# Eight transformer-like macro blocks on one core: splitting steps moved from VectorE, two banks for late expert layers, last maxima by halves, fillers, a new order

**Trace summary.** How to read it: one execution, slowest core, us unless ns; L and a number is a source line. 1 busy time by engine, 2 the same in 40 slices (tenths; PEclk the granted TensorE clock), 3 DMA queues, 4 the chain that set the end, 5 groups by cost and what they waited for, 6 DMA issues and landing times.

```text
span 3051.5 us, 30205 instructions
## 1 busy us (share of the span) xinstructions
PE 2483.4 (81%) x8456; PEld 873.8 (29%) x8498; DVE 2444.5 (80%) x3541; ACT 1701.9 (56%) x2836; POOL 1644.4 (54%) x1305
## 2 busy tenths in 40 slices
PE   3577675788788977999878878898788888988987
PEld 1122222223233232223332323222232323233222
DVE  2388889899989998989899999999998978256261
ACT  2556544765565737584746658385646463643533
POOL 2167676585844866376737776377646751121102
PEclk7699887889799988798979989998899989999978
DMA  2033232233322323133312323133323321121111
GB/s 89 25 104 98 83 110 85 68 97 103 105 76 66 115 91 104 46 102 95 121 53 93 112 92 112 64 108 106 103 80 95 104 77 39 50 73 57 50 33 42
DMA packets 161048, 253.92 MB, mean 83 GB/s; under 512 B 20336, under 2 KB 58864, under 8 KB 160624
## 3 DMA queue, kind: packets, MB, share of 16 engines
q1 hardware_dynamic: 160880, 251.98, 26.1%
HBM read 233.81 MB, written 16.52 MB: 82 GB/s over the span
## 4 chain that ended last, share of the span: by engine, by line
DVE 34%; PE 24%; issue 15%; ACT 14%; POOL 10%; DMA 3%; another core or an unknown queue 0%; DVEq 0%; SPq 0%; POOLq 0%; ACTq 0%
PE ps L509 24%; DVE nmx L1180 8%; DVE rh L1262 8%; POOL rb L1627 4%; ACT ps L1572 3%; ACT tN L1518 2%; ACT L1309 2%; DVE xif L1248 2%; DVE rh L1268 2%; DMA cr<-shares 2%; POOL tF L1648 2%; DVE xib L1248 2%; POOL rh L1617 2%; POOL tF L1641 1%; DVE tF L1120 1%
## 5 line engine op out<-in xcount | busy, mean ns | idle before, releaser
L1262 DVE TENSOR_TENSOR_SCAN rh<-ps,rb 128x512 f32<-128x512 f32 x512 | 622.7, 1216 | 98.8 <-ACT ps L1572 85.2
L1180 DVE TENSOR_REDUCE nmx<-ps 128x1 f32<-128x512 f32 (+3 forms) x864 | 525.5, 658 | 51.4 <-remote 35.6
L1518 ACT ACTIVATE tN<-ps 128x512 f32<-128x512 f32 (+1 forms) x896 | 461.1, 563 | 145.8 <-PE ps L509 144.5
L1617 POOL TENSOR_TENSOR rh<-rh,cs 128x512 f32<-128x512 f32 x208 | 314.6, 1517 | 346.7 <-DVE rh L1262 345.8
L509 PE MATMUL ps<-tN,strip 128*64 128x512 f32 (+3 forms) x2048 | 483.2, 563 | 3.3 <-issue 2.1
L1627 POOL TENSOR_TENSOR rb<-duf,bs 128x512 f32<-128x512 f32 x256 | 387.1, 1527 | 116.4 <-DVE rh L1262 113.2
L1627 POOL TENSOR_TENSOR rb<-dub,bs 128x512 f32<-128x512 f32 x256 | 384.4, 1519 | 73.0 <-DVE rh L1262 70.3
L509 PE MATMUL ps<-hF,W 128*128 128x512 f32 x592 | 344.8, 666 | 75.6 <-DVE tF L1120 47.3
L509 PE MATMUL ps<-Ks,Qs 128*128 128x512 bf16 (+3 forms) x982 | 304.2, 377 | 49.1 <-DVE nmx L1180 32.8
L509 PE MATMUL ps<-tF,W 128*128 128x512 f32 x544 | 294.5, 634 | 31.2 <-POOL tF L1648 20.9
L1641 POOL TENSOR_TENSOR tF<-tF,cr 128x512 f32<-128x512 f32 x128 | 186.3, 1458 | 232.8 <-DVE tF L1124 147.7
(11 more groups left out here) (240 smaller groups left out, 3795.0 us busy)
## 6 DMA issues: line engine op xcount, KB each, us to landing
cr<-shares SPq DMA_DIRECT2D x256, 256.0 KB, 3.4
bs<-rowsf SPq DMA_DIRECT2D x128, 256.0 KB, 3.6
cs<-rowsf SPq DMA_DIRECT2D x128, 256.0 KB, 3.2
bs<-rowsb SPq DMA_DIRECT2D x128, 256.0 KB, 3.6
cs<-rowsb SPq DMA_DIRECT2D x128, 256.0 KB, 3.3
parts<-spl SPq DMA_DIRECT2D x32, 384.0 KB, 2.7
Qs<-parts SPq DMA_DIRECT2D x384, 32.0 KB
Ks<-parts SPq DMA_DIRECT2D x384, 32.0 KB
```

Source lines behind the costliest of these rows:

```text
L1180: red(nmx[:, 4 * qt + 2 * (i // 4) + a, i % 4:i % 4 + k], o[:, 0:k * nk].rearrange("p (k c) -> p k c", k=k), AX.X, ALU.max, negate=True).t ...
L1262: eng.tensor_tensor_scan(rh[n % NH][:, g, :], PS, rb[n % NBB][:, g, :], 0.0, ALU.mult, ALU.add).then_inc(s_h, 1)
L1518: act(tN[m % NP][:, a, 0:nq], PA[a][:, 0:nq], ACT.Exp).then_inc(s_ex, 1)
L1617: tt(h, h, cs[n % NB][:, :], ALU.mult).then_inc(s_cp, 1)
```

**Starting point.**

| | before |
|---|---|
| time, median of 3 | 3050.88 us (3049.23 to 3051.01) |
| profiled execution | 3053.32 us, span 3051.5 us |
| TensorE busy | 2483.4 us (81%) |
| VectorE busy | 2444.5 us (80%) |
| ScalarE busy | 1701.9 us (56%) |
| GpSimd busy | 1644.4 us (54%) |
| granted TensorE clock, mean | 0.89 |
| chain that ended last | VectorE 34%, TensorE 24%, issue 15%, ScalarE 14%, GpSimd 10%, DMA 3% |

**Task.**

```python
x = x + 0.5 * _L0_ffn_ref(_layernorm(x), ...)    # r, k, v gates
x = x + _L0_attn_ref(_layernorm(x), ...)         # rmsnorm, gated scan over 512 steps, 32 states
x = x + 0.5 * _L0_ffn_ref(_layernorm(x), ...)
x = x + 0.5 * _L1_ffn_ref(_layernorm(x), ...)    # router over 8 experts, capacity by a running count
x = x + _L1_attn_ref(_layernorm(x), ...)         # state space scans forward and backward, 256 x 16 states
x = x + 0.5 * _L1_ffn_ref(_layernorm(x), ...)
x = x + 0.5 * _L2_ffn_ref(_layernorm(x), ...)    # 16 experts of width 64, top 2, and a shared expert
x = x + _L2_attn_ref(_layernorm(x), ...)         # causal attention, 16 heads of 8
x = x + 0.5 * _L2_ffn_ref(_layernorm(x), ...)
x = x + 0.5 * _L3_ffn_ref(_layernorm(x), ...)    # 8 experts, top 2
x = x + _L3_attn_ref(_layernorm(x), ...)         # full attention, 16 heads of 8, q and k normed by head
x = x + 0.5 * _L3_ffn_ref(_layernorm(x), ...)
```

**Patch.**

- The splitting of queries and keys keeps the value in the PSUM bank `PL`. ScalarE copies a part out in bf16, and TensorE adds minus this part to the bank by a matmul with minus the identity (`lessb`); VectorE's subtractions are gone. The norm of the third attention layer writes its result to `PL`.
- The negated maximum has two parts in place of three. The router of the second layer writes its mask in bf16 at once, and `att0` takes both of its norms from one average of squares.
- In the last steps the `ffn2` jobs are `ffn2w`: gates and ups of the experts alternate between `PF[1]` and `PS`.
- The last attention's maxima (`halves`) use the banks `PS` and `PL`, and their parts are made and sent once for each half of the heads.
- From batch 5 on the second scores contract over all 128 rows in place of 50 of 64.
- In batch 0, three matmuls of the identity run after each step of the first layers on TensorE, into a bank that nothing else uses then.
- `ORDER` is rewritten for all engines (not shown).

```diff
-    "att0": chain("avg2 uzg U Z Y", "sq2 ln2 rs2 u z g ut dt na", "xn du scan hg y", "x", ln=LN1),
...
+    "att0": chain("uzg U Z Y", "u z g ut dt na", "xn h du scan hg y", "x", ln={"pe": "cen avg", "act": "hc sq ln ln2 rs2 rs"}),
...
+    "ffn2w": chain("lg G0 G1 U0 G2 T U1 " + " ".join(f"G{u + 1} D{u - 2} U{u}" for u in range(2, 8)) + " D6 U8 D7 D8",
+                   "ex si0 si1 cr " + numbered("si#", *"2345678"),
+                   ROUTER + "e2 mx2 eq2 v2 m2 mask2 both half c " + " ".join(f"sl{u} pr{u}" for u in range(9)) + " x",
+                   numbered("w#", *"12345678")),
...
-    "prep2": chain("q k v", "q k v s0q s1q s0k s1k", "d0q d1q d0k d1k", ln=LN1),
-    "prep3": chain("q k v bdq bdk", "q sqq k sqk v lnq rsq lnk rsk s0q s1q s0k s1k", "nq nk d0q d1q d0k d1k", ln=LN1),
-    "maxima": chain("T", "", "n0 n1 n2 n3 ct", ln={}),
+    "prep2": chain("q r0q r1q k r0k r1k v", "s0q s1q s2q s0k s1k s2k v", "", ln=LN1),
+    "prep3": chain("q k v bdq bdk r0q r1q r0k r1k", "q sqq k sqk v lnq rsq lnk rsk s0q s1q s2q s0k s1k s2k", "nq nk", ln=LN1),
+    "maxima": chain("T", "", "n0 n1 ct", ln={}),
+    "halves": chain("T0 T1", "", "n00 n10 ct0 n01 n11 ct1", ln={}),
...
+        LATE = [(B - 1, "a3")]
...
-                    jf[b, n] = Job(F, kind, b)
+                    jf[b, n] = Job(F, kind + "w" if kind == "ffn2" and k >= B else kind, b)
...
-                    ja[b, n], jx[b, n] = Job(A, "att", b), Job(X_, "maxima", b)
+                    ja[b, n], jx[b, n] = Job(A, "att", b), Job(X_, "halves" if (b, n) in LATE else "maxima", b)
...
+        def gates(j, u):
+            return PS if j.kind == "ffn2w" and u % 2 else PF[1]
...
+        FULL = 5
...
+        XB = [PS, PL]
...
+                    last = u - (2 if two else 1)
+                    if last >= 0:
+                        eng.wait_ge(*j.dve(f"pr{last}"))
+                    mm(gates(j, u), w("l2g", 128 * u - 128, 128 * u) if u else w("sg"), hF[:, :]).then_inc(*F.by_pe(j, f"G{u}"))
...
                 gate(0)
                 yield
+                if two:
+                    gate(1)
+                    yield
                 up(0)
                 yield
-                gate(1)
+                gate(2 if two else 1)
...
-                mm(PL, w(n + "q"), h).then_inc(*L.by_pe(j, "q"))
-                yield
-                eng.wait_ge(*j.act("sqq" if l3 else "q"))
-                mm(PL, w(n + "k"), h).then_inc(*L.by_pe(j, "k"))
-                yield
-                eng.wait_ge(*j.act("sqk" if l3 else "k"))
+
+                def rest(c, i):
+                    eng.wait_ge(*j.act(f"s{i}{c}"))
+                    mm(PL, lessb[:, :], spl["qk".index(c)][:, i, :], start=False, skip_group_check=True).then_inc(
+                        *L.by_pe(j, f"r{i}{c}"))
+
+                for c in "qk":
+                    if c == "k":
+                        eng.wait_ge(*j.act("sqq" if l3 else "s2q"))
+                    mm(PL, w(n + c), h).then_inc(*L.by_pe(j, c))
+                    yield
+                    if not l3:
+                        for i in range(2):
+                            rest(c, i)
+                            yield
+                eng.wait_ge(*j.act("sqk" if l3 else "s2k"))
...
+                    if late:
+                        if u >= len(XB):
+                            eng.wait_ge(s_red, tops_of(n) + u - len(XB) + 1)
...
+                    o, k = XB[u % len(XB)] if late else PA[bank_of(u)], len(pieces)
...
+                        cb = cbN[:, :, :, :].rearrange("p t k e -> p (t k e)")
+                        for i in range(NT):
+                            at = i * 32 + 16 * g
+                            t = eng.transpose(o[:, i * 128:(i + 1) * 128], cb[:, at:at + 16], identb[:, :])
+                        t.then_inc(*X_.by_pe(j, f"T{g}"))
+                        yield
+                if late:
+                    return
+                eng.wait_ge(*j.dve("n1"))
+                o, cb = PA[0][0:32, 0:256].bitcast(BF16), cbN[:, :, :, :].rearrange("p t k e -> p (t k e)")
                 for i in range(NT):
-                    t = eng.transpose(o[:, i * 128:(i + 1) * 128], cb[:, i * 48:(i + 1) * 48], identb[:, :])
...
+                    rows = slice(0, 128) if j.b >= FULL else slice(64 * a, 64 * a + 50)
...
                     for kt, c, nq in tiles:
-                        t = mm(PA[a][:, c:c + nq], Ks[64 * a:64 * a + 51, i, a, 128 * kt:128 * kt + 128],
-                               Qs[64 * a:64 * a + 51, i, T - nq:T], start=c == 0, skip_group_check=True)
+                        t = mm(PA[a][:, c:c + nq], Ks[rows, i, a, 128 * kt:128 * kt + 128],
+                               Qs[rows, i, T - nq:T], start=c == 0, skip_group_check=True)
...
+            def filled(units, n, bank):
+                for i, _ in enumerate(units):
+                    if i == 0:
+                        eng.wait_ge(s_set, SET["identb"])
+                    for _ in range(n):
+                        mm(bank, identb[:, :], identb[:, :].unsqueeze(1).broadcast_to([128, 4, 128]))
+                    yield
...
+                    yield from filled(units, 3, PO[:, 0, :]) if b == 0 and n in ("f0", "at", "f1", "l1") else units
...
                 eng.memset(hA[:, 0:PAD], 0.0).then_inc(s_set, 1)
+                ts(lessb[:, :], w("ident"), -1.0, None, ALU.mult)
...
                 yield from norm
-                yield from router(j, sm, A, 8, "rev8")
-                mask = sm.mask[:, :, 0:8]
-                eng.wait_ge(*j.dve("mask"))
-                cp(sm.mk[:, :, :], mask).then_inc(*k.by_dve(j, "mk"))
-                yield
+                yield from router(j, sm, A, 8, "rev8", mask=sm.mk[:, :, :])
...
-                    for c, q, r, sp in qk:
-                        eng.wait_ge(*j.act("rs" + c))
-                        stt(q, q, w("a3w" + c), r, ALU.mult, ALU.mult).then_inc(*L.by_dve(j, "n" + c))
-                        yield
-                for c, q, r, sp in qk:
-                    eng.wait_ge(*j.act("s0" + c))
-                    tt(q, q, sp[:, 0, :], ALU.subtract).then_inc(*L.by_dve(j, "d0" + c))
-                    yield
-                    eng.wait_ge(*j.act("s1" + c))
-                    tt(sp[:, 2, :], q, sp[:, 1, :], ALU.subtract).then_inc(*L.by_dve(j, "d1" + c))
-                    yield
+                    for i, c in enumerate("qk"):
+                        eng.wait_ge(*j.act("s2q" if i else "lnk"))
+                        stt(PL, tL[:, i, :], w("a3w" + c), tL[:, 2 + i, :], ALU.mult, ALU.mult).then_inc(*L.by_dve(j, "n" + c))
+                        yield
...
+            def small_parts(j, n, g):
+                def of(t):
+                    return t.rearrange("p (t x) e -> p t x e", t=NT)[:, :, 2 * g:2 * g + 2, :]
+                eng.wait_ge(s_red, tops_of(n) + 32 * (g + 1))
+                c, cb = of(nmx[:, :, :]), [of(cbN[:, :, k, :]) for k in range(2)]
+                cp(cb[0], c).then_inc(*X_.by_dve(j, f"n0{g}"))
+                yield
+                eng.wait_ge(*j.dve(f"n0{g}"))
+                tt(cb[1], c, cb[0], ALU.subtract).then_inc(*X_.by_dve(j, f"n1{g}"))
+                yield
+                eng.wait_ge(*j.pe(f"T{g}"))
+                cp(cTN[32 * g:32 * g + 16, :], (XB[0] if g else PA[0])[0:16, 0:256].bitcast(BF16)).then_inc(
+                    *X_.by_dve(j, f"ct{g}"))
+                yield
...
+                    if j.kind == "halves" and u % 32 == 31:
+                        yield from small_parts(j, n, u // 32)
+                if j.kind == "halves":
+                    return
...
-                tt(c, c, cb[0], ALU.subtract).then_inc(*X_.by_dve(j, "n1"))
-                yield
-                eng.wait_ge(*j.dve("n1"))
-                cp(cb[1], c).then_inc(*X_.by_dve(j, "n2"))
-                yield
-                eng.wait_ge(*j.dve("n2"))
-                tt(cb[2], c, cb[1], ALU.subtract).then_inc(*X_.by_dve(j, "n3"))
+                tt(cb[1], c, cb[0], ALU.subtract).then_inc(*X_.by_dve(j, "n1"))
                 yield
                 eng.wait_ge(*j.pe("T"))
-                cp(cTN[:, :], PA[0][0:48, 0:256].bitcast(BF16)).then_inc(*X_.by_dve(j, "ct"))
+                cp(cTN[0:32, :], PA[0][0:32, 0:256].bitcast(BF16)).then_inc(*X_.by_dve(j, "ct"))
...
-                yield from ln1(j, PL, hA[:, PAD:], rL)
-                eng.wait_ge(*j.dve("h"))
-                act(rL[:, :], hA[:, PAD:], ACT.Square).then_inc(*L.by_act(j, "sq2"))
-                yield
-                yield from root(j, Bk, Bk, e8, "avg2", "ln2", "rs2")
+                eng.wait_ge(*j.pe("cen"))
+                act(hA[:, PAD:], PL, ACT.Copy).then_inc(*L.by_act(j, "hc"))
+                yield
+                act(rL[:, :], PL, ACT.Square).then_inc(*L.by_act(j, "sq"))
+                yield
+                use(LE)
+                eng.wait_ge(*j.pe("avg"))
+                act(rL[:, :], PL, ACT.Ln, bias=e5).then_inc(*L.by_act(j, "ln"))
+                yield
+                use(LE)
```

(155 more changed lines are left out.)

224 lines of the change are left out of this document (98 added, 126 removed).

**Estimate beforehand.** VectorE was taken to bound the kernel between 300 and 2600 us, with TensorE and waits after. Terms 45 + 15 + 8 + 5 = 73 us, from 3051 to about 2977 us, range 2915 to 3032, 0.87 faster.

**Outcome.** The edit saved 3.2% of the run time.

The changed kernel takes 2951.09 us (median; 2943.43 to 2957.21), against 3050.95 us before (the three executions of the table and one more): a ratio of 0.9678, with a 95% interval of 0.9661 to 0.9695.

What follows compares the result with a forecast made beforehand.

Steps and rivals of the forecast that it cites:

- VectorE holds the middle: Middle, 300 to 2600 us: VectorE bounds it; splitting subtractions moved to TensorE and ScalarE take off 45 of 58.9 us.
- Fillers, 5 us: First 150 us, clock 0.72: full clock would save some 20 us of TensorE time, 5 left after the fillers' own time.
- Maxima by halves in own banks, 15 us: Last attention: its 32.4 us of maxima start under earlier work in own banks; 17 us of matmuls stay, 15 go.
- Two banks, 8 us for seven experts: Late experts: two banks hide 1.14 us of TensorE between VectorE's steps for some seven experts, 8 us.
- The other side: Middle: fixed rewritten order and 64 added matmuls on 86% busy TensorE lengthen the batch period 2%, about 3095 us; slower 0.09.

**Why the prediction was right, and where its sum was off.**

The forecast was 2977 us from 3051, a gain of about 74 (its terms, 73 in sum, give 2978); measured were 2951 and a gain of 98 to 100, within the range and faster as said. The main cause is the shorter middle, where VectorE's work was cut and the order rewoven around it: 50.0 of the 102 us between the profiled spans, and with 53.4 us of idle work put back on VectorE the kernel took 41 us more, 35 of them there. The start gave 25.8 us and the end 26.5. Set against the forecast's terms (45 for the middle, 15 + 8 for the end, 5 for the start) 20.8 of the 29 us that the sum lacked lie in the start.

- *VectorE holds the middle, and of 58.9 us of splitting subtractions 45 come off.* Right in what binds. VectorE lost 69.7 us over the run, 8.7 a batch with the small steps, and the batch shrank from 310.4 to 303.3 us, by 7.1. The 53.4 us put back on VectorE in the changed kernel cost 0.77 of their time. But the forecast took the removal for the cause and the new order only for a risk. With the 64 subtractions cut to one column in the kernel before and its old order kept, 36.9 us of VectorE work gave back 12 us, a third; 10.3 us turned into longer waits for ScalarE, the remainder was not found. How the middle's 50 us divide between parts and order can't be read from these runs, since no run had the new steps in the old order. That 45 came so near to 50 is in part luck.
- *Fillers, 5 us: at full clock 20 us less TensorE time in the first 150 us, of which the fillers' own time leaves 5.* The mechanism was right; the term that was mis-sized is the 15 us charged for the fillers' own time. Without fillers the first product for the scans came 14.7 us later (138.5 in place of 123.8), and the kernel took 2961.04 us, 7 by the ratio or 10 by the medians. The notes called the Trainium skill, "TensorE: Matmul & The Clock Gate", Part 1, say that the default state is throttled and activity releases it; the trace agrees, with 2.07 us for a pair of f32 matmuls in the third layer without fillers and 1.13 with them. The profile's clock for the first 150 us, 0.71 without and 0.85 with fillers, is weaker evidence: in another run without fillers it read 0.88 while the same pair took 2.07 us. The start gained 25.8 us in all; without fillers the first mark comes at 332.1 and not at 316.7, so they hold 15.4 of it. Of the other 10, the shorter double norm, which stood in no term, shows 4.2 us; the remainder was not isolated.
- *Maxima by halves in own banks, 15 us: 32 us of maxima leave the path, 17 of their matmuls stay.* The mechanism was right; the size stays open. With the last maxima whole again the kernel took 2979.39 us, 32 us more by the ratio, but the two kernels in their own orders differ by only 6 us from the last expert job of the second layer to the end, with some 12 us of earlier maxima moved behind that point. The forecast charged the matmuls 0.26 us each on top of the maxima. In the stretch that went they were slow: while VectorE alone sets the pace the granted clock is 0.55 (0.58 in the kernel before) and TensorE is busy 31.5 of 35 us with 56 matmuls, 0.56 us each; woven among other matmuls they ran at a clock of 0.93.
- *Two banks, 8 us for seven experts.* Right for one job, 8.3 and 7.2 us for two of the last batch, and an expert took 3.62 us in place of 4.44. The term counted one such job: three late jobs have two banks, two of them gained, and the stretch of the third gained nothing (83.6 us before, 85.3 after). With one bank in the new order the kernel took 49 us more, but the 15 to 17 us a job of that run are no measure of the change: the new order puts a third maximum between VectorE's steps of each expert.
- *The other side, a batch period 2% longer by TensorE's added work in a new order*, did not come: TensorE rose only from 518 to 530 of 600 us in the middle, as its mean clock went from 0.91 to 0.94. What that higher clock is worth in the middle was not isolated.

The undone parts cost 7 to 10, 41, 49 and 32 us, some 130 in sum, more than the 100 that the change gained. They are not shares of the gain: an undo can also break an order that was woven for the part.

**What to carry to other kernels.**

Where one engine is busy nine tenths of a periodic stretch, work put on it cost some eight tenths of its time here; work taken off it came back only when the fixed order and the waits of the others followed, and a third of it when they did not. Price an undo in a statically ordered kernel as change plus misfit, and compare the job's own duration in both original orders for the change alone. A phase that was paced by another engine also cost TensorE its clock here; a few idle matmuls after each step at the start (7 to 10 us of the whole), or other matmuls woven in between, were worth trying. Check a clock by the durations of the same matmuls, not by its mean alone.

**What the runs showed of the hardware.**

Splitting subtractions with both inputs in SBUF had a long tail of durations, and the same width with one input in PSUM had none (shortest, median, longest in ns; both of the kernel before):

```profile
L1169 DVE TENSOR_TENSOR tL<-tL,spl x32: 658/686/2837, 461.7 to 2884.9; 128x512 f32<-128x512 f32 x32
```
```profile
L1124 DVE TENSOR_TENSOR tF<-tF,ps x128: 651/686/690, 396.3 to 2824.4; 128x512 f32<-128x512 f32 x128
```

The mean of the first was 992 ns and its median 686. In a run of the kernel before with these subtractions done for one column, the step still took up to 2061 ns, with a median of 154:

```profile
L1171 DVE TENSOR_TENSOR tL<-tL,spl x32: 127/154/2061, 464.9 to 2867.2; 128x1 f32<-128x1 f32 x32
```

So that tail is a wait, not work, and the trace of that run shows for what. Two of the long steps, each with GpSimd's instruction beside it (start us, us):

```profile
1177.07 2.34 POOL L1605 TENSOR_TENSOR duf<-dtf,xif 128x1024 f32<-128x1024 f32 x1 [13.87 <-DVE dtf L1067]
1177.37 2.06 DVE L1171 TENSOR_TENSOR tL<-tL,spl 128x1 f32<-128x1 f32 x1 [0.31 <-ACT spl L1504]
```
```profile
1658.30 1.26 POOL L1629 TENSOR_TENSOR rb<-duf,bs 128x512 f32<-128x512 f32 x1 [0.71 <-DVE rh L1264]
1658.52 1.05 DVE L1171 TENSOR_TENSOR tL<-tL,spl 128x1 f32<-128x1 f32 x1 [0.30 <-ACT spl L1504]
```

Both end within 0.02 us of GpSimd's instruction (1179.43 and 1179.41; 1659.57 and 1659.56). Near the end of the run, where GpSimd ran nothing beside them (2582 to 2587 and 2865 to 2869 us), all eight such steps took 0.15 to 0.16 us. The Trainium skill, "VectorE: DVE Perf Modes", section "Two Vector instructions with no wait between them", says that the second SBUF input is read through an interface that is shared with GpSimd; the rows agree. So part of the 58.9 us that the change took from VectorE was waiting for GpSimd: 64 steps at the median of 0.69 us would have been 44.

Rows of zeros in the contraction (128 in place of 50) changed the time by no more than its uncertainty (2951.94 us with 50 rows in all batches, 2951.09 with 128 from batch 5 on).
